# A long convolution with a quantised feed-forward block: other output banks and other orders of work on four engines

## The chip, the cores and the metric

The kernel runs on the 8 cores of one Trainium2 chip. Each core has five engines with a program of their own: TensorE (PE) multiplies matrices, VectorE (DVE), ScalarE (ACT) and GpSimd (POOL) work on rows, SyncE (SP) starts transfers; POOL starts transfers too. Every program is executed in its order, and an instruction waits for counters (semaphores) that others raise. PE writes only to PSUM, eight banks of 2 KB for each of 128 partitions. The time is that of the slowest core, in microseconds (us) of the device.

## The reference

32 sequences of 128 channels and 2048 positions. Each channel is convolved with a kernel that 64 complex modes generate, masked by a length, and each row of 2048 goes through a gated feed-forward block whose activations are rounded to 127 steps per row; the input is added at the end.

```
K = 2 * einsum('hn,hnl->hl', Ct, exp(dtA * l)).real            # kernel of channel h from 64 modes
y = causal_conv(x, K) + x * D[:, None];  y *= (l < length)
def dynamic_quant(v, inv):                                     # per row
    s = max(|v * inv|) / 127;  return round(v * inv / s), s
qg, sg = dynamic_quant(bf16(y), inv_gate);  qu, su = dynamic_quant(bf16(y), inv_up)
gate = (qg @ w_gate.T) * sg * s_wgate;      up = (qu @ w_up.T) * su * s_wup       # 2048 -> 1024
inter = bf16(clip(silu(gate) * up, -10, 10))
qi, si = dynamic_quant(inter, inv_inter)
out = x + (qi @ w_down.T) * si * s_wdown                       # 1024 -> 2048
```

## The kernel before

A core has 16 channels, in four groups of four: four channels of 32 sequences make the 128 rows of a tile for the feed-forward block. The groups go through the same steps, interleaved by hand; group i is named by the first number of a call.

The convolution of a group cuts the 2048 positions into blocks of 128. `high_part` (ACT) and `low_part` (DVE or POOL) split x into two fp16 parts; `make_d`, `high_c` and `low_c` make a table, `turn_b` (PE) couples it with the modes into `b_ps`, `high_b` and `low_b` split that; `states` (PE) sums blocks into states; seven steps of `high_states` (ACT), `low_states` (DVE) and `double` (PE) run along the sequence, each waiting for the one before; `within` and `from_states` (PE) write the result of a channel to one of the two banks of `y_ps`, `y_rows` (ACT) takes it to SBUF.

The feed-forward block of a group: `turn_y` (PE) transposes y into `tp_ps`; `scaled`, `largest`, `scale` (DVE) multiply by inv, find the largest value and the scale, once for the gate (0) and once for up (1); `rounded_gate`, for the first group in two halves `rounded_first` (ACT), and `rounded_up` (POOL) round; `turn_q` (PE) transposes q in halves of 1024, `turned_q` (ACT) takes these to SBUF; `gate_up(m, n)` (PE) has 16 matmuls of 512 columns, n = 0, 1 for the gate and 2, 3 for up; the doublings of the next group are put between its matmuls. Then `gate` (DVE), `silu` (ACT), `weighted` (POOL), `up`, `inner`, `largest_inner`, `scale_inner` (DVE), `rounded_inner` (ACT), `turn_inner` (PE), `turned_inner` (ACT), `down(m, n)` (PE, 8 matmuls for 512 columns), `result` (DVE) and the store (SP).

What shares what: the eight banks are `y_ps` (YY), `s_ps` (SS), `mm_ps` (MM) and `tp_ps`, two each. `qT_ps` names the banks of `turn_q`, `b_ps` those of `turn_b`, `qiT_ps` those of `turn_inner`, `gu_ps` and `dn_ps` those of the products. `spread` copies the scale vectors from one row to all 128 with a matmul, and ACT takes them to SBUF; `scaled(0, 1)` needs the last of them.

Transfers: POOL issues those of the weights (`load_w`, `load_wd`), fp32 in memory and bf16 in SBUF, a megabyte each, in one queue; SP issues x, tables, residuals and stores in another. `gate_up(0, 2)` waits for all four up transfers, `down(0, 0)` for all five of the down weights. The down weights land where the early groups have their tables, so the last three are issued when group 1 is convolved. An x load of group 2 or 3 waits until the slot it goes to is read (`u_lo`, raised by `low_part`).

## Time and profile before

| | before |
|---|---|
| median of 3 runs (lowest, highest) | 215.78 us (215.63, 216.14) |
| profiled execution | 216.79 us |
| its span on the slowest core, number 4 | 215.0 us |
| spans of the 8 cores | 212.2 to 215.0 us |
| busy on core 4: PE, DVE, ACT, POOL | 180.3, 139.6, 91.3, 85.9 us |
| weight loads of PE (beside its matmuls) | 104.9 us |
| read from and written to HBM | 36.24 and 4.22 MB |

The busy time of an engine is a mean over stages with different limits, so the stages are read one by one: where PE stands still, and what released it. Matmuls are pipelined, and the ends of them are modelled; consecutive rows of PE therefore overlap by some tenths. A line number is that of the kernel before; in the kernel after, the same function stands a few lines off.

### The profile page before, as it was taken

How to read it: one execution, taken by the hardware profiler on the slowest of the kernel's cores; microseconds unless marked ns; L12 is line 12 of the kernel's file. 1: busy time of each engine (PE TensorE's matmuls, PEld its weight loads, DVE VectorE, ACT ScalarE, POOL GpSimd, SP SyncE). 2: the span in 40 equal slices, each digit the busy share in tenths (PEclk: the TensorE clock that was granted, in tenths of full speed). 3: DMA queues.
4: the chain of work that ended last, by engine and by line, in shares of the span. 5: the costliest groups of instructions: out<-in, count | busy, mean ns of one | idle time of the engine just before them, and what ended most of it. 6: DMA issues, size and time to landing. Idle time of an engine off the chain costs nothing.

```text
span 215.0 us, 3575 instructions; the slowest of 8 cores (212.2 to 215.0 us)
## 1 busy us (share of the span) xinstructions
PE 180.3 (84%) x1354; PEld 104.9 (49%) x1368; DVE 139.6 (65%) x293; ACT 91.3 (42%) x169; POOL 85.9 (40%) x107
## 2 busy tenths in 40 slices
PE   0999797599806999998668969896989999999980
PEld 0333384267406658944546426654754455544550
DVE  6999994578747231299954998255269957168560
ACT  2498862246644347314459073321730353230200
POOL 7649301302991890440596679000000070040870
PEclk9999999579985999999999999999999999999997
DMA  3999938999999999999992274871002497000475
GB/s 107 156 120 220 188 108 167 193 150 186 138 202 161 224 190 173 170 164 159 172 153 53 82 114 102 167 185 40 5 0 81 95 162 250 2 0 5 106 183 101
DMA packets 14695, 28.11 MB, mean 131 GB/s; under 512 B 1724, under 2 KB 4044, under 8 KB 14422
## 3 DMA queue, kind: packets, MB, share of 16 engines
q0 software_dynamic: 5328, 12.58, 39.2%
q1 hardware_dynamic: 9350, 15.29, 30.3%
q8 instruction: 11, 0.18, 0.3%
q14 instruction: 6, 0.05, 0.1%
HBM read 36.24 MB, written 4.22 MB: 188 GB/s over the span
## 4 chain that ended last, share of the span: by engine, by line
PE 55%; DVE 29%; ACT 8%; issue 4%; DMA 1%; DVEq 0%; ACTq 0%
PE y_ps L1634 9%; PE mm_ps L1634 6%; DVE xs L1258 5%; DVE amax L1265 5%; PE s_ps L1677 4%; PE s_ps L1522 4%; PE y_ps L1557 4%; PE mm_ps L1677 3%; PE y_ps L1677 3%; PE s_ps L1634 3%; PE y_ps L1570 3%; PE mm_ps L1494 3%; PE tp_ps L1605 3%; PE tp_ps L1701 2%; PE s_ps L1534 2%
## 5 line engine op out<-in xcount | busy, mean ns | idle before, releaser
L1634 PE MATMUL y_ps<-wu,qT 128*128 128x512 bf16 x123 | 28.8, 379 | 0.3
L643 POOL TENSOR_SCALAR xs<-xs,rs 128x2048 f32<-128x2048 f32 x4 | 7.9, 1982 | 50.0 <-DVE rs L1274 50.0
L1258 DVE TENSOR_TENSOR xs<-tp_ps,inv_gu 128x1024 f32<-128x1024 bf16 x16 | 18.6, 1215 | 14.0 <-PE tp_ps L1587 11.2
L1634 PE MATMUL mm_ps<-wg,qT 128*128 128x512 bf16 x93 | 20.9, 379 | 0.2
L1132 DVE SCALAR_TENSOR_TENSOR xst<-s_ps,sign,xst 128x128 f16<-128x128 f32 x21 | 7.3, 346 | 19.7 <-ACT xst L734 19.7
L768 ACT ACTIVATE qT<-tp_ps 128x1024 bf16<-128x1024 int16 x16 | 15.5, 1019 | 9.3 <-PE tp_ps L1605 9.2
L1265 DVE TENSOR_REDUCE amax<-xs 128x1 f32<-128x2048 f32 x8 | 18.2, 2276 | 0.1
L734 ACT ACTIVATE xst<-s_ps,sign 128x128 f16<-128x128 f32 x21 | 7.7, 366 | 23.9 <-PE s_ps L1534 19.3
L1634 PEld LDWEIGHTS y_ps<-wu,qT 128*128 128x128 bf16 x128 | 11.7, 97 | 12.3
L1605 PE MATMUL tp_ps<-ident,xs 128*128 128x128 bf16 x128 | 9.3, 231 | 7.8 <-DVE xs L1258 7.8
L1677 PE MATMUL s_ps<-wd,tab_t 128*128 128x512 bf16 (+1 forms) x62 | 13.5, 365 | 1.7 <-DVE xo L1350 1.6
L638 POOL TENSOR_TENSOR q_gate<-q_gate,sw_u 128x512 f32<-128x512 f32 x8 | 10.0, 1276 | 12.0 <-ACT q_gate L775 11.9
L1634 PEld LDWEIGHTS mm_ps<-wg,qT 128*128 128x128 bf16 x96 | 9.2, 98 | 11.0
L1534 PEld LDWEIGHTS s_ps<-xst,lam 128*128 128x128 f16 x216 | 7.5, 97 | 13.2 <-issue 12.3
L745 ACT ACTIVATE y<-y_ps 128x512 bf16<-128x512 f32 x16 | 9.1, 602 | 11.3 <-PE y_ps L1570 11.3
L1534 PE MATMUL s_ps<-xst,lam 128*128 128x32 f16 x216 | 8.3, 178 | 6.5 <-DVE xst L1132 6.4
L1605 PEld LDWEIGHTS tp_ps<-ident,xs 128*128 128x128 bf16 x128 | 8.4, 104 | 9.7 <-DVE xs L1258 8.7
L1557 PE MATMUL y_ps<-u,tab_t 128*128 128x512 f16 x36 | 10.6, 406 | 2.0 <-DVE q_gate L1294 1.6
L1695 PE MATMUL tp_ps<-wd,pick 10*128 10x512 f32 x8 | 7.4, 1072 | 4.9 <-DMA wd<-s_down 4.9
L751 ACT ACTIVATE xs<-xs,rs 128x2048 f32<-128x2048 f32 x3 | 6.0, 1997 | 11.4 <-DVE rs L1274 11.4
L1677 PEld LDWEIGHTS s_ps<-wd,tab_t 128*128 128x128 bf16 x64 | 6.1, 98 | 8.5 <-DVE xo L1350 2.1
L1570 PE MATMUL y_ps<-xst,tab_c 128*128 128x224 f16 x72 | 8.4, 259 | 1.6 <-DVE xst L1132 1.6
(233 smaller groups left out, 387.6 us busy)
## 6 DMA issues: line engine op xcount, KB each, us to landing
wg<-w_gate POOLq DMA_DIRECT2D x4, 1024.0 KB, 17.3
wu<-w_up POOLq DMA_DIRECT2D x4, 1024.0 KB, 27.6
wd<-w_down POOLq DMA_DIRECT2D x3, 1024.0 KB, 20.9
x_stage<-x_conv SPq DMA_DIRECT2D x9, 256.0 KB, 8.5
...
```

The costliest lines, as they stand in the source:

```text
L638: pool.tensor_tensor(out=gate, in0=gate, in1=sw_u[:, part], op=ALU.mult).then_inc(weighed, 1)
L745: act.activation(y[:, :, c, :], y_ps[:, c % 2, :].rearrange("p (i b) -> p i b", b=B), ACT.Copy, scale=1.0 / KSCALE).then_inc(y_ready, 1)
L768: act.activation(qT[:, n // 2, 8 * (n % 2):8 * (n % 2) + 8, :].rearrange("p k t -> p (k t)"), qT_ps[n].bitcast(I16), ACT.Copy).then_inc(qT ...
L1258: last = dve.tensor_tensor(out=xs[:, g, part], in0=tp_ps[:, half, :], in1=inv_gu[:, g, part], op=ALU.mult)
L1265: dve.tensor_reduce(amax[:, g:g + 1], xs[:, g, :], axis=AX.X, op=ALU.max, apply_absolute_value=True).then_inc(amax_ready, 1)
L1522: last = pe.matmul(s_of[g][:, c, 0:SCOLS].rearrange("p (k b) -> p k b", b=B), tab_b[:, c, w, P * odd:P * odd + P], blocks(u_of[g][:, c, v, ...
L1534: last = pe.matmul(s_of[g][:, c, B * n + B:B * n + 2 * B], lam_of[g][:, w, c, :, :].rearrange("p f n -> p (f n)"), xst_of[g][:, v, c, B * ...
L1557: pe.matmul(y_ps[:, s, :], tab_t_g[:, c, 0:P, w], u[:, c, v, :], start=(w == 0 and v == 0), stop=False, skip_group_check=True)
L1570: last = pe.matmul(blocks(y_ps[:, s, :], 2 + odd, STATES), tab_c[:, c, w, P * odd:P * odd + P], xst[:, v, c, :].rearrange("p (k b) -> p k ...
L1605: last = pe.transpose(qT_ps[n][:, P * k:P * k + P], q_of[g][:, P * blk:P * blk + P], ident[:, :])
L1634: last = pe.matmul(gu_ps[m][n], qT[:, g, k, :], w[:, k, 512 * half:512 * half + 512], start=(k == 0), stop=(k == NB - 1))
L1677: last = pe.matmul(dn_ps[m][n][:, 0:width], qiT_of[m % 2][:, k, :], wd[:, k, first:first + width], start=(k == 0), stop=(k == KIN - 1))
```

## The change

The first q of the gate goes to `y_ps` instead of `tp_ps` and no longer waits for `scaled(0, 1)`; `states(1)` comes ahead of it. The turned inner values of group 0 go to `s_ps`, the last `turn_b` to `y_ps`, and the four down products of group 0 have four banks instead of two. Waits follow the banks. The orders on PE, DVE, ACT and POOL are changed as the diff shows. POOL sends all four up transfers right behind the gate ones, and it no longer does `low_part(3, 0)` and `(3, 1)`, which go to DVE.

PE behind the spreads of group 0 (L1701; L1702 after): L1605 (L1609) is `turn_q(0, 0)`, L1522 (L1525) `states(1)`, L1634 (L1635) `gate_up(0, 0)`, L1534 (L1537) a doubling. Before:

```order
L1587 MATMUL tp_ps<-ident,y 128x128 x16
L1701 MATMUL s_ps<-xo,xs 128x512 x4
L1605 MATMUL tp_ps<-ident,xs 128x128 x16
L1522 MATMUL mm_ps<-wd,tab_b 128x224 x24
L1634 MATMUL s_ps<-wg,qT 128x512 x6
L1534 MATMUL mm_ps<-wd 128x32 x12
```

and now:

```order
L1590 MATMUL tp_ps<-ident,y 128x128 x16
L1702 MATMUL s_ps<-xo,xs 128x512 x4
L1525 MATMUL mm_ps<-wd,tab_b 128x224 x24
L1609 MATMUL y_ps<-ident,xs 128x128 x16
L1635 MATMUL s_ps<-wg,qT 128x512 x8
L1537 MATMUL mm_ps<-wd 128x32 x12
```

The 24 matmuls of the states stand ahead of the 16 transposes, which write to y_ps.

PE from the end of group 2's convolution (L1570; L1573) to the states of group 3 (L1522; L1525): L1650 (L1651) is `turn_inner(0)`, L1587 (L1590) `turn_y(2)`, L1634 (L1635) `gate_up(1, 0)` and `(1, 1)`, L1677 (L1678) `down(0, n)`, L1494 (L1497) `turn_b(3)`, L1605 (L1609) a `turn_q`. Before:

```order
L1570 MATMUL y_ps<-xst,tab_c 128x7x32 x6
L1650 MATMUL mm_ps<-ident,q_gate 128x128 x8
L1587 MATMUL tp_ps<-ident,y 128x128 x16
L1634 MATMUL mm_ps<-wg,qT 128x512 x32
L1677 MATMUL s_ps<-wd,tab_t 128x512 x24
L1494 MATMUL mm_ps<-xst,tab_c 128x128 x24
L1677 MATMUL s_ps<-wd,tab_t 128x512 x8
L1605 MATMUL tp_ps<-ident,xs 128x128 x16
L1522 MATMUL s_ps<-u,tab_b 128x224 x24
```

and now:

```order
L1573 MATMUL y_ps<-xst,tab_c 128x7x32 x6
L1609 MATMUL tp_ps<-ident,xs 128x128 x16
L1635 MATMUL mm_ps<-wg,qT 128x512 x16
L1590 MATMUL tp_ps<-ident,y 128x128 x16
L1651 MATMUL s_ps<-ident,q_gate 128x128 x8
L1635 MATMUL mm_ps<-wg,qT 128x512 x16
L1678 MATMUL s_ps<-wd,tab_t 128x512 x16
L1497 MATMUL y_ps<-xst,tab_c 128x128 x24
L1678 MATMUL mm_ps<-wd,tab_t 128x512 x16
L1525 MATMUL s_ps<-u,tab_b 128x224 x24
```

`turn_q(1, 1)` has come behind the convolution, `gate_up(1, 0)` ahead of `turn_y(2)` and `turn_inner(0)`; two of the down products go to mm_ps.

ACT from the rows y of group 2 (L744) to the copy of the turned inner values of group 0 (L780), now: L705 is `high_part(3, c)`, L767 `turned_q(1, 1)`, L762 `rounded_inner(0)`, L718 `high_c(3)`.

```order
L744 ACTIVATE y<-y_ps 128x16x32 x2
L705 ACTIVATE u<-x_stage 128x512 x2
L744 ACTIVATE y<-y_ps 128x16x32 x2
L767 ACTIVATE qT<-tp_ps 128x1024 x2
L762 ACTIVATE q_gate<-q_gate,rs_i 128x1024
L718 ACTIVATE tab_c<-tab_b 128x4x256
L705 ACTIVATE u<-x_stage 128x512 x2
L780 ACTIVATE tab_t<-s_ps 128x512 x2
```

In the kernel before, `turned_inner(0)` (L781 there) stood ahead of `high_c(3)` and of all four `high_part(3, c)`.

The diff, without the parts that only repeat a move shown above:

```diff
-                 mm_ps[:, :, :].rearrange("p a b -> p (a b)"), mm_ps[:, :, :].rearrange("p a b -> p (a b)"))]
+                 mm_ps[:, :, :].rearrange("p a b -> p (a b)"), y_ps[:, :, :].rearrange("p a b -> p (a b)"))]
-        qT_ps = [tp_ps[:, 0, :], tp_ps[:, 1, :]] * 2
+        qT_ps = [[y_bf[:, 0, :], y_bf[:, 1, :], tp_ps[:, 0, :], tp_ps[:, 1, :]]]
+        qT_ps += [[tp_ps[:, 0, :], tp_ps[:, 1, :]] * 2] * (GROUPS - 1)
+        qiT_ps[0] = [s_bf[:, 1024 * half:1024 * half + INNER // 2] for half in range(2)]
-        dn_ps = [SS + SS] + [MM + YY] * (TAIL - 1) + [SS + MM, YY + SS + MM]
+        dn_ps = [SS + MM] + [MM + YY] * (TAIL - 1) + [SS + MM, YY + SS + MM]
 # POOL
-            load_w(1, 0)
+            for k in range(0, NB, 4):
+                load_w(1, k)
             pool.wait_ge(c1_lo, 2)
-            load_w(1, 4)
...
             make_d(2)
-            load_w(1, 8)
-            load_w(1, 12)
...
             weighted(0, 1)
+            make_d(3)
             rounded_up(1)
-            make_d(3)
             coupling(3)
             low_c(3)
-            low_part(3, 0)
-            low_part(3, 1)
+            pool.wait_ge(u_lo, 3 * CPG + 2)
             low_part(3, 2)
 # ACT
             high_states(0, 1)
-            spread(1)
             high_states(0, 2)
             spread(1)
             high_states(0, 3)
+            spread(1)
...
-            spread(3)
+            spread(4)
             rounded_first(0)
             rounded_first(1)
-            spread(1)
             turned_q(0, 0, 0, 1)
+            high_states(1, 0)
             turned_q(0, 0, 1, 2)
             high_c(2)
+            high_states(1, 1)
             high_part(2, 2)
-            high_states(1, 0)
-            high_states(1, 1)
...
+            for n in range(4):
+                high_states(3, n)
             turned_q(2, 0)
-            for n in range(STATES):
+            for n in range(4, STATES):
                 high_states(3, n)
+            turned_q(2, 1)
             y_rows(3, 0)
 # DVE
             rotation(1)
-            low_b(1, 0)
-            low_b(1, 1)
             scaled(0, 0)
+            low_b(1, 0)
+            low_b(1, 1)
             largest(0, 0)
...
             low_states(2, 4)
+            up(0, 1)
+            largest_inner(0, 0)
+            low_states(2, 5)
+            inner(0, 1)
+            low_states(2, 6)
             largest(1, 1)
             scale(1, 1)
-            up(0, 1)
-            low_states(2, 5)
-            largest_inner(0, 0)
-            inner(0, 1)
-            low_states(2, 6)
             largest_inner(0, 1)
             scale_inner(0)
+            low_part(3, 0)
+            low_part(3, 1)
             scaled(2, 0)
             scaled(2, 1)
+            gate(1, 0)
+            gate(1, 1)
+            result(0, 0)
+            result(0, 1)
+            low_b(3, 0)
+            low_b(3, 1)
             largest(2, 0)
             scale(2, 0)
             largest(2, 1)
-            gate(1, 0)
             scale(2, 1)
...
+            up(1, 1)
             low_states(3, 6)
-            up(1, 1)
 # PE
             def turn_q(i, g):
-                pe.wait_ge(xs_ready, 2 * i + 2)
+                if g == 1 or i > 0:
+                    pe.wait_ge(xs_ready, 2 * i + 2)
 # PE, states(3)
-                    pe.wait_ge(o_ready, 4)
+                    pe.wait_ge(o_ready, 2)
 # PE, gate_up
-                elif m == 1 and n == 0:
-                    pe.wait_ge(qiT_sb, 2)
                 elif m == 1 and n == 2:
-                    pe.wait_ge(y_ready, 3 * CPG)
+                    pe.wait_ge(tb_ready, 2 * GROUPS)
 # PE, down
                 if m == 0 and n >= 2:
-                    pe.wait_ge(o_ready, n - 1)
+                    pe.wait_ge(g_scaled, n + 1)
```

## Rows read from the trace of the kernel before

**Rows 1.** Spans of the cores: span, mean granted TensorE clock.

```profile
core 4: 215.0 us, clock 0.963
```

**Rows 2.** Busy us (count) by stretch: PE, PEld, DVE, ACT, POOL; clock, DMA share.

```profile
52.00:92.00 40.00, 31.92 (x328) 23.22 (x328) 17.63 (x27) 20.06 (x34) 24.55 (x21) 0.91 1.05 178
...
66.30:70.80 4.50, 4.50 (x40) 4.26 (x41) 2.24 (x1) 3.40 (x4) 0.00 (x0) 0.67 1.05 190
...
92.00:114.00 22.00, 17.55 (x184) 11.02 (x186) 17.98 (x27) 9.83 (x14) 10.29 (x6) 1.00 0.99 161
114.00:123.00 9.00, 8.25 (x57) 4.39 (x56) 7.04 (x7) 4.06 (x8) 6.41 (x5) 1.00 0.18 49
123.00:158.10 35.10, 29.63 (x288) 19.43 (x289) 18.74 (x35) 15.88 (x25) 8.75 (x7) 1.00 0.45 98
158.10:209.00 50.90, 50.64 (x274) 25.19 (x278) 34.69 (x54) 11.60 (x14) 15.21 (x12) 1.00 0.39 91
```

**Rows 3.** Timeline of PE, 54 to 71 us: start, length, line, what [idle before].

```profile
54.69 3.75 PE L1701 MATMUL s_ps<-xo,xs 128*128 128x512 f32 x8
66.28 1.89 PE L1605 MATMUL tp_ps<-ident,xs 128*128 128x128 bf16 x16 [7.84 <-DVE xs L1258]
...
71.10 1.24 PE L1634 MATMUL s_ps<-wg,qT 128*128 128x512 bf16 x5
```

**Rows 4.** Timeline of DVE and ACT, 58 to 69 us.

```profile
58.39 2.29 DVE L1265 TENSOR_REDUCE amax<-xs 128x1 f32<-128x2048 f32 x1
61.10 2.19 ACT L757 ACTIVATE xs<-xs,rs 128x1024 f32<-128x1024 f32 x2 [2.88 <-DVE rs L1274]
63.87 2.35 DVE L1258 TENSOR_TENSOR xs<-tp_ps,inv_gu 128x1024 f32<-128x1024 bf16 x2 [2.80 <-ACT inv_gu L797]
...
67.35 1.94 ACT L768 ACTIVATE qT<-tp_ps 128x1024 bf16<-128x1024 int16 x2 [3.58 <-PE tp_ps L1605]
```

**Rows 5.** Tile wu, transfers issued from 59 to 64 us.

```profile
L503 POOL DMA_DIRECT2D wu<-w_up x2: 750/776/803, 59.3 to 60.1; - x2
DMA to landing us min/median/max: 25.8/28.7/31.6
```

**Rows 6.** Timeline of PE on core 1, 88 to 94.6 us.

```profile
92.21 1.90 PE L1634 MATMUL y_ps<-wu,qT 128*128 128x512 bf16 x8 [1.05 <-DMA wu<-w_up]
```

**Rows 7.** Timeline of PE, 92 to 159 us.

```profile
92.45 1.67 PE L1634 MATMUL y_ps<-wu,qT 128*128 128x512 bf16 x7
...
109.31 1.32 PE L1570 MATMUL y_ps<-xst,tab_c 128*128 128x224 f16 x12 [1.59 <-DVE xst L1132]
...
123.06 3.62 PE L1677 MATMUL s_ps<-wd,tab_t 128*128 128x512 bf16 x16
...
128.28 1.90 PE L1677 MATMUL s_ps<-wd,tab_t 128*128 128x512 bf16 x7 [1.61 <-DVE xo L1350]
...
134.83 2.47 PE L1522 MATMUL s_ps<-u,tab_b 128*128 128x224 f16 x24 [0.69 <-DVE z_room L1350]
...
149.27 0.81 PE L1557 MATMUL y_ps<-u,tab_t 128*128 128x512 f16 x3 [1.63 <-DVE q_gate L1294]
...
158.10 3.40 PE L1677 MATMUL mm_ps<-wd,tab_t 128*128 128x512 bf16 x15
```

**Rows 8.** Timeline of DVE, 91 to 111 us.

```profile
91.71 2.35 DVE L1258 TENSOR_TENSOR xs<-tp_ps,inv_gu 128x1024 f32<-128x1024 bf16 x2
...
110.13 0.16 DVE L1326 RECIPROCAL rs_i<-sc_i 128x1 f32<-128x1 f32 x1
```

**Rows 9.** Tile x_stage, its transfers over the whole span.

```profile
DMA to landing us min/median/max: 2.9/8.5/16.9
```

**Rows 10.** Tile wd, transfers issued from 86 to 96 us.

```profile
L506 POOL DMA_DIRECT2D wd<-w_down x3: 561/716/764, 89.0 to 90.5; - x3
DMA to landing us min/median/max: 18.7/23.5/26.0
```

**Rows 11.** DMA queues from 100 to 108 us: packets, MB, share of 16 engines.

```profile
q0 software_dynamic: 342, 1.31, 102.1%
```

More of the change, by code:

```diff
@@ L1245, in _ @@
             coupling(1)
[L1246 to L1247 removed]
+            for c in range(CPG):
+                low_part(1, c)
             rotation(1)
[L1249 to L1250 removed]
             def scaled(i, g):
@@ L1400, in _ @@
             largest(2, 1)
-            gate(1, 0)
             scale(2, 1)
-            gate(1, 1)
-            result(0, 0)
-            result(0, 1)
+            low_states(3, 0)
             result(0, 2)
-            low_b(3, 0)
-            low_b(3, 1)
+            low_states(3, 1)
             result(0, 3)
-            for n in range(4):
-                low_states(3, n)
+            low_states(3, 2)
+            low_states(3, 3)
             up(1, 0)
@@ L1771, in _ @@
             convolve(2, 3)
+            turn_q(1, 1)
+            gate_up(1, 0)
+            turn_y(2)
             turn_inner(0)
-            turn_y(2)
-            gate_up(1, 0)
             gate_up(1, 1)
-            for n in range(3):
-                down(0, n)
+            down(0, 0)
+            down(0, 1)
             turn_b(3)
+            down(0, 2)
             down(0, 3)
+            states(3)
+            gate_up(1, 2, {3: (3, 0), 9: (3, 1), 15: (3, 2)})
             turn_q(2, 0)
-            states(3)
-            gate_up(1, 2, {1: (3, 0), 7: (3, 1), 13: (3, 2)})
-            gate_up(1, 3, {3: (3, 3), 11: (3, 4)})
+            gate_up(1, 3, {2: (3, 3), 10: (3, 4)})
+            turn_q(2, 1)
             within(3, 0)
```

40 lines of the change are left out of this document (17 added, 23 removed).

## The prediction

> **What bounds the kernel now.** I read the spans of the cores first, then busy time by stretch, then PE in order of time with the waits in it, and last the landings of the transfers. The slowest core is core 4 with a span of 215.0 us; its profiled execution took 216.79 us, so 1.8 us lie around the span [rows 1]. From 158.1 us to the end PE has 50.64 us of work in 50.9 us [rows 2]: that stretch is PE's own length, and nothing in it is moved by the change. Whatever brings down(1, 0) forward, which starts at 158.10 [rows 7], brings the end forward by as much. Ahead of it lie three stretches.
>
> First, at 58.4 us PE has done its spreads and idles 7.84 us, until turn_q(0, 0) at 66.28 [rows 3]. The reader is to see why it waits for so long although q of the gate was ready early: DVE has the first largest value from 58.39, ACT rounds q from 61.10 to 63.3 and only then copies the last spread row, for which scaled(0, 1) waits 2.80 us [rows 4], and turn_q(0, 0) waits for scaled(0, 1) because both use the same bank.
>
> Second, the up weights. The last two of their four transfers are issued at 59.3 and 60.1 us and take 25.8 and 31.6 us, so the last lands at 91.7 [rows 5]. PE takes its first up matmul at 92.45 [rows 7]: 0.75 us behind the landing. Core 1 comes to that point earlier and there stands waiting for exactly this transfer, 1.05 us, until 92.21 [rows 6]. From 52 to 92 us the DMA engines have a share of 1.05, and 0.99 from 92 to 114 [rows 2]: they are full, and the queue of the weights always has at least one more megabyte behind the one that is landing.
>
> Third, from 92 to 158.1 PE idles (22.0 - 17.55) + (9.0 - 8.25) + (35.1 - 29.63) = 4.45 + 0.75 + 5.47 = 10.67 us [rows 2], in pieces: 1.59 where from_states(2, 0) waits for DVE's low states, 1.61 where down(0, 2) waits for the result that still stands in its bank, 1.63 where within(3, 1) waits for up(1, 1) [rows 7].
>
> **The change part by part.** *Ahead of the up weights.* turn_q(0, 0) now goes to y_ps and no longer waits for scaled(0, 1); states(1) is ahead of it, in the time in which PE idles. Even if nothing before 61.10 gets shorter, its first half can start when ACT has rounded one half, 61.10 + 1.1 = 62.2; with half of a turn (0.45) and half of the 1.94 us in which ACT takes both halves to SBUF, the first gate matmul starts near 63.7 instead of 71.10 [rows 3, 4]: 7.4 us earlier, and more by what the new orders in group 0 yield. The gate weights, ahead of all up ones in the queue, I take as landed by then. So PE would reach the first up matmul at 92.45 - 7.4 = 85.0 or before. But its weights are not there. Sending all up transfers at 38 us instead of two of them at 59 us puts them behind the same megabytes in the same queue, and the engines had no free share in which to take them sooner [rows 2]. I take the landing as unchanged, 91.7. Of everything gained up to here 92.45 - 91.7 = 0.75 us is left on the path. This also covers the risk on that side: an x load or a POOL step that comes 6 us late changes nothing.
>
> *What the wait is worth.* While PE stands from about 85 to 91.7, DVE goes on: scaled(1, 0) (2.35, behind 91.7 now [rows 8]) and largest(1, 0) (2.29, as the first one [rows 4]) are done before. These 4.6 us are what the doublings of group 2 waited for, and the 4.45 us of the first stretch go, except for 0.35 (while DVE does up(0, 0) and scaled(1, 1), 3.0 us and a low state, PE has 13 matmuls and a doubling) and 0.5 in two smaller waits. Against it stands the clock. After the idle time up to 66.28 PE had a granted clock of 0.67 in the mean of 66.3 to 70.8, partly its lower level of 1.2 GHz [rows 2]: 4.5 x 0.33 = 1.5 us of work lost. I charge 1.5; the ends are 0 and 3.5, the latter if all 16 matmuls of gate_up(0, 2) ran at half rate (seven take 1.67 us at the full clock [rows 7], 16 some 3.5).
>
> *From turn_q(1, 1) to down(0, 0).* gate_up(1, 0) is now ahead of turn_y(2) and turn_inner(0), so PE has work while ACT rounds and copies. The next wait is the new one: on ACT turned_inner(0) is now behind high_part(3, 2) and high_part(3, 3). Their x rows are only sent when DVE has done low_part(3, 0) and (3, 1), which now stand behind scale_inner(0): now scale_inner(0) ends at 110.3, 17.8 us behind the first up matmul [rows 7, 8]; DVE's head start of 4.6 us is used up by the clock, by largest(1, 1) that is now ahead of it (2.3) and by the handovers between, so I keep 17.8 and add 0.65 for each low part: requests 18.5 and 19.1 us after the landing of the up weights, with the down weights still running (in before they land until 90.5 + 26.0 = 116.5, 24.8 us after it [rows 10]). Loads of this size took 2.9 to 16.9 us, 8.5 in the median [rows 9]; with 8.5 and some 1.3 more for the second it lands at 29.0, the copy (0.6) and half of turned_inner (0.5) end at 30.1. PE's own way from the first up matmul to down(0, 0) is 123.06 - 92.45 = 30.6 us now [rows 7], less 5.2 idle, plus 1.5 of clock and 0.85 of waits: 27.8. The wait is 2.3 us. Ends: 0 (loads of 2.9 us) and 10 (of 16.9).
> The Trainium skill, DMA: Bandwidth & Descriptors, section Queues, rings and completion order, says that each DMA engine takes turns between the queues that have work, a packet each. By that rule, a load of 128 rows, eight for each engine, would wait for eight packets of weights: 342 of them took 8 us on 16 engines [rows 11], 0.37 us each, so 3.0 us on top of the 2.9 of an undisturbed load. The second load would then land at 28.2 instead of 29.0 and the sum be 0.8 us lower; the trace's 8.5 us is what I use.
>
> *From down(0, 0) to down(1, 0).* A bank for each down product takes the 1.61 us; states(3), which waits for two results instead of four, loses its 0.69; up(1, 1) ahead of low_states(3, 6) takes the 1.63 [rows 7]. What is late next: low_states(3, 0) behind both largest of group 2 (0.35), y_rows(3, 0) behind turned_q(2, 1) on ACT (0.7), and small ones, 0.5 in all. POOL's make_d(3) moves ahead of rounded_up(1): it runs while PE waits for the up weights, so it costs nothing; without that cover its three operations would hold turn_q(1, 1) by up to 6.8 us.
>
> *The sum.* -0.75 (landing) - 10.67 (idle) + 1.5 (clock) + (0.35 + 0.5) + 2.3 + (0.35 + 0.7 + 0.5) = -5.2 us. Against the profiled execution 216.8 - 5.2 = 211.6; it lies 1.0 above the median of 215.78, so the median becomes 210.6 us. By the ends of the two unknown costs alone (clock 0 to 3.5, the wait for x 0 to 10) it is 206.8 to 220.3.
>
> **The rivals.** *A: the up weights land earlier.* For it: nothing but the earlier issue. Against it: the share of 1.05. If they came before PE, the next wall is the down weights at 116.5: down(0, 0) could start there instead of at 91.7 + 30.1 = 121.8, 5.3 us more: 205.3.
>
> *B: the idle time mostly returns.* The 4.7 us of new waits (0.85, 2.3, 1.55) were worked out along four engines, and each handover adds some tenths that I can't see. If half as much again or nearly twice as much comes back (7 to 9) and the clock takes 1.5, the gain is 10.67 + 0.75 - 1.5 less 7 to 9, 0.9 to 2.9 us: 212.9 to 214.9.
>
> *C, slower: the x loads hold turned_inner(0).* The place is ACT's order, high_part(3, 2) and (3, 3) ahead of turned_inner(0), with loads that are asked for late and into full engines. At the 16.9 us that one such load took [rows 9], and 1.3 more for the second, it lands at 37.4, down(0, 0) starts at 38.5 instead of 30.1, and the idle PE pays the clock once more (1.5): 210.6 + 8.4 + 1.5 = 220.5. It decides from about 13.5 us per load (8.5 + 5.2). Against it: that load had two more of the same queue ahead of it, and the weights end soon after the request, whereupon loads take 2.9.
>
> *D: the change doesn't bring PE forward.* If the first gate matmul came no earlier (a wait that replaces the one on scaled(0, 1)), DVE's head start is gone too, and only the part behind down(0, 0) is left, 1.6 + 0.7 + 1.6 less 1.55 of new waits: some 2.4 us, less 2.3 for the x loads: 215.7, no change.
>
> **How the numbers follow.** The forecast 0.58, with a range of its own of 207.5 to 212.5; A 0.10; B 0.18; C 0.08; D 0.06. The measurement can tell about 0.2%, 0.4 us. Faster than 215.35: forecast, A, B and a little of D, 0.87; no change: most of D, 0.04; slower: C and the worst of B, 0.09. For eight in ten I take 205.0 to 214.5: it holds the forecast's cases and most of A and B, and leaves C and D out.
>
> **What would show it.** In the profile after, the first gate matmul stands near 60 to 64 us, PE waits 5 to 10 us for the DMA of w_up ahead of its first up matmul, and that one starts at 91 to 92 us at the lower clock: if it starts clearly earlier, A is right and the step on the full engines is wrong. scaled(1, 0) and largest(1, 0) lie before it. Behind it down(0, 0) starts some 30 us and down(1, 0) some 60 us later; a wait of ACT at L706 for x_stage of more than a few us just ahead of turned_inner(0) speaks for C. From down(1, 0) to the end the distance should be what it is now. If PE does not wait for w_up at all and yet starts there at 92, D is what happened.

## The result, and the profile after

The kernel after takes 208.00 us (median of 4 runs, 207.21 to 208.15), the kernel before beside it 215.96 us (215.63 to 216.21): a ratio of 0.9625, 95% interval 0.9596 to 0.9653. The prediction was 210.6 us, in a range of 205.0 to 214.5. The profiled execution of after took 207.96 us. Ratios here and below compare only executions in which neither half of the chip ran at a lower clock than the other; of one kernel, largest(1, 1) back, two such executions stand, and no ratio.

The slowest core is now core 5 (span, mean granted clock of TensorE), beside [rows 1]:

```profile
core 5: 206.2 us, clock 0.975
```

Busy time by stretch on core 5 (PE, PEld, DVE, ACT, POOL; then granted clock, DMA share, GB/s), beside [rows 2]. The stretches begin at the first up matmul (91.75), at turn_q(1, 1) (109.9), down(0, 0) (120.24) and down(1, 0) (150.7):

```profile
52.00:91.75 39.75, 27.53 (x288) 19.05 (x287) 18.34 (x28) 16.52 (x28) 27.59 (x22) 0.91 1.06 179
91.75:95.20 3.45, 3.45 (x21) 1.46 (x22) 0.00 (x0) 0.00 (x0) 0.00 (x0) 0.59 1.07 154
91.75:109.90 18.15, 17.43 (x156) 10.13 (x156) 12.70 (x22) 8.36 (x13) 1.97 (x1) 0.92 1.05 168
109.90:120.24 10.34, 9.35 (x74) 5.33 (x73) 7.16 (x8) 6.32 (x9) 5.88 (x5) 1.00 0.79 171
120.24:150.70 30.46, 29.22 (x288) 19.11 (x289) 20.39 (x37) 14.86 (x24) 7.55 (x7) 1.00 0.34 88
150.70:201.80 51.10, 51.10 (x283) 25.28 (x280) 34.91 (x54) 11.62 (x15) 15.16 (x12) 1.00 0.29 91
```

The timeline of PE on core 5 (start, length, line, what, idle time before it and its releaser), beside [rows 3, 7]: turn_q(0, 0) in two halves, the first gate matmul, the first up matmul, double(2, 3), down(0, 0), double(3, 0), within(3, 2), down(1, 0):

```profile
56.42 0.62 PE L1609 MATMUL y_ps<-ident,xs 128*128 128x128 bf16 x8 [1.07 <-ACT xs L756]
57.46 0.62 PE L1609 MATMUL y_ps<-ident,xs 128*128 128x128 bf16 x8 [0.42 <-ACT xs L756]
59.55 2.75 PE L1635 MATMUL s_ps<-wg,qT 128*128 128x512 bf16 x8 [1.47 <-DMA wg<-w_gate]
...
91.75 3.29 PE L1635 MATMUL y_ps<-wu,qT 128*128 128x512 bf16 x8 [8.92 <-DMA wu<-w_up]
...
100.55 0.45 PE L1537 MATMUL s_ps<-xst,lam 128*128 128x32 f16 x12 [0.39 <-DVE xst L1133]
...
120.24 3.61 PE L1678 MATMUL s_ps<-wd,tab_t 128*128 128x512 bf16 x16 [0.99 <-ACT tab_t L780]
...
132.12 0.45 PE L1537 MATMUL s_ps<-xst,lam 128*128 128x32 f16 x12 [0.30 <-DVE xst L1133]
...
145.85 0.81 PE L1560 MATMUL y_ps<-u,tab_t 128*128 128x512 f16 x3 [0.69 <-ACT y L744]
...
150.71 1.46 PE L1678 MATMUL mm_ps<-wd,tab_t 128*128 128x512 bf16 x6
```

On DVE (core 5), the product of inner(0, 1) and low_part(3, 0) and (3, 1); on ACT, the copies of the last x rows, ahead of turned_inner(0); and what the transfers of these rows took (tile x_stage, 95 to 125 us), beside [rows 9]:

```profile
104.21 0.69 DVE L1304 TENSOR_TENSOR q_gate<-q_gate,inv_i 128x512 f32<-128x512 bf16 x1
...
108.72 3.11 DVE L1182 TENSOR_TENSOR u<-x_stage,u 128x512 f16<-128x512 f32 x2
```

```profile
118.31 1.30 ACT L705 ACTIVATE u<-x_stage 128x512 f16<-128x512 f32 x2 [3.81 <-DMA x_stage<-x_conv]
119.52 1.07 ACT L780 ACTIVATE tab_t<-s_ps 128x512 bf16<-128x512 int16 x2
```

```profile
DMA to landing us min/median/max: 7.1/7.5/7.9
```

What to see: PE comes to the up weights at 82.8 and stands 8.92 us for their transfer (their landing is called the wall below); the first up matmul is only 0.70 us earlier than in before (92.45). From there to down(1, 0) it is 58.96 us instead of 65.65, and PE idles (18.15 - 17.43) + (10.34 - 9.35) + (30.46 - 29.22) = 2.95 us there instead of 10.67. From down(1, 0) to PE's end hardly anything moved (51.0 us before, 51.2 after). Of the 8.8 us by which the span is shorter, 0.70 lie at the landing and 6.69 behind it; 1.62 lie behind PE's last matmul (5.90 us before, 4.28 after), where the last nine stores took 4.1 us to land (median, profiled execution) in before and 2.6 in after.

### The profile page after: what moved, and what is told of

It reads as the page before. It is cut to its first block, busy times and chain, and to the rows that moved or that the text cites. A ratio compares the mean times of both kernels' runs of the same rounds, so it can differ in the third digit from the quotient of the medians.

```text
span 206.2 us, 3588 instructions; the slowest of 8 cores (203.1 to 206.2 us)
## 1 busy us (share of the span) xinstructions
PE 179.8 (87%) x1368; PEld 103.0 (50%) x1368; DVE 140.6 (68%) x295; ACT 91.4 (44%) x169; POOL 82.7 (40%) x105
## 3 DMA queue, kind: packets, MB, share of 16 engines
HBM read 36.24 MB, written 4.22 MB: 196 GB/s over the span
## 4 chain that ended last, share of the span: by engine, by line
PE 46%; DVE 23%; DMA 18%; another core or an unknown queue 4%; ACT 3%; issue 3%; POOL 0%; SPq 0%
PE y_ps L1635 12%; DMA wg<-w_gate 11%; PE mm_ps L1635 7%; PE s_ps L1678 5%; DMA x_stage<-x_conv 3%; PE mm_ps L1678 3%; PE y_ps L1678 3%; DVE amax L1262 3%; PE s_ps L1635 3%; DMA tab_t<-kpad 3%; PE tp_ps L1609 2%; PE y_ps L1560 2%; DVE u L1182 2%; PE y_ps L1573 2%
## 5 line engine op out<-in xcount | busy, mean ns | idle before, releaser
L1635 PE MATMUL y_ps<-wu,qT 128*128 128x512 bf16 x128 | 31.0, 392 | 8.9 <-DMA wu<-w_up 8.9
L1635 PEld LDWEIGHTS y_ps<-wu,qT 128*128 128x128 bf16 x128 | 12.1, 100 | 22.2 <-DMA wu<-w_up 9.0
L1635 PE MATMUL mm_ps<-wg,qT 128*128 128x512 bf16 x96 | 21.4, 379 | 0.0
L767 ACT ACTIVATE qT<-tp_ps 128x1024 bf16<-128x1024 int16 x14 | 13.7, 1020 | 4.2 <-PE tp_ps L1609 4.0
L1635 PEld LDWEIGHTS mm_ps<-wg,qT 128*128 128x128 bf16 x96 | 9.3, 98 | 10.6
L744 ACT ACTIVATE y<-y_ps 128x512 bf16<-128x512 f32 x16 | 9.2, 599 | 6.7 <-PE y_ps L1573 6.7
L1678 PE MATMUL mm_ps<-wd,tab_t 128*128 128x512 bf16 (+1 forms) x56 | 12.0, 364 | 0.0
L1537 PEld LDWEIGHTS s_ps<-xst,lam 128*128 128x128 f16 x216 | 7.2, 96 | 7.8 <-issue 6.2
L1678 PE MATMUL s_ps<-wd,tab_t 128*128 128x512 bf16 (+1 forms) x48 | 10.0, 361 | 1.0 <-ACT tab_t L780 1.0
L1635 PE MATMUL s_ps<-wg,qT 128*128 128x512 bf16 x32 | 9.2, 434 | 1.5 <-DMA wg<-w_gate 1.5
L1560 PE MATMUL y_ps<-u,tab_t 128*128 128x512 f16 x36 | 9.7, 378 | 0.9 <-ACT y L744 0.9
L1537 PE MATMUL s_ps<-xst,lam 128*128 128x32 f16 x216 | 8.1, 176 | 1.7 <-DVE xst L1133 1.4
L505 POOL DMA_DIRECT2D wg<-w_gate x4 | 3.3, 836 | 14.8 <-DMA tab_t<-kpad 14.2
L705 ACT ACTIVATE u<-x_stage 128x512 f16<-128x512 f32 x9 | 5.4, 624 | 8.4 <-DMA x_stage<-x_conv 8.3
```

Of the source, the lines that this page charges most:

```text
L744: act.activation(y[:, :, c, :], y_ps[:, c % 2, :].rearrange("p (i b) -> p i b", b=B), ACT.Copy, scale=1.0 / KSCALE).then_inc(y_ready, 1)
L767: act.activation(qT[:, n // 2, 8 * (n % 2):8 * (n % 2) + 8, :].rearrange("p k t -> p (k t)"), qT_ps[i][n].bitcast(I16), ACT.Copy).then_inc ...
L1537: last = pe.matmul(s_of[g][:, c, B * n + B:B * n + 2 * B], lam_of[g][:, w, c, :, :].rearrange("p f n -> p (f n)"), xst_of[g][:, v, c, B * ...
L1560: pe.matmul(y_ps[:, s, :], tab_t_g[:, c, 0:P, w], u[:, c, v, :], start=(w == 0 and v == 0), stop=False, skip_group_check=True)
L1635: last = pe.matmul(gu_ps[m][n], qT[:, g, k, :], w[:, k, 512 * half:512 * half + 512], start=(k == 0), stop=(k == NB - 1))
L1678: last = pe.matmul(dn_ps[m][n][:, 0:width], qiT_of[m % 2][:, k, :], wd[:, k, first:first + width], start=(k == 0), stop=(k == KIN - 1))
```

## The experiments

How they are read: the landing of the up weights differs by some us between cores and executions whatever the kernel, so a median says less about an order than the distance from the first up matmul to what follows. The table has means over the 8 cores of the profiled execution of each kernel, read from each core's timeline of PE (the first up matmul, and from it to down(0, 0) and down(1, 0)).

| kernel | time, median | first up matmul | to down(0, 0) | to down(1, 0) |
|---|---|---|---|---|
| before | 215.96 | 91.8 | 30.6 | 65.5 |
| after | 208.00 | 90.3 | 28.3 | 58.8 |
| front alone | 216.52 | 90.5 | 31.8 | 66.7 |
| without the front | 208.04 | 91.5 | 27.3 | 58.1 |
| up transfers late | 207.93 | 89.8 | 28.1 | 58.6 |
| half of the up weights | 197.34 | 81.0 | 26.7 | 57.3 |
| matmuls in the wait | 210.31 | 91.0 | 28.6 | 60.1 |
| turned_inner first | 209.72 | 91.6 | 27.8 | 58.3 |
| gate transfer early | 208.77 | 90.2 | 27.6 | 58.2 |
| largest(1, 1) back | 212.12, 213.30 | 92.1 | 30.9 | 61.5 |
| largest(1, 1) alone | 215.66 | 91.5 | 30.7 | 64.9 |
| banks back | 217.58 | 92.2 | 28.0 | 66.3 |
| loads late | 208.01 | 87.7 | 29.3 | 60.1 |
| both last ideas | 207.98 | 86.6 | 27.7 | 60.0 |

The kernel before, run beside each of them, took 216.0 to 216.5 us. Kernels whose program is the same up to the landing, such as after, turned_inner first and banks back, have it at 90.3, 91.6 and 92.2: 2 us of a difference of medians can be that alone.

**The front alone**, put into the kernel before: first q in y_ps, states(1) ahead of turn_q(0, 0), the early orders of ACT and DVE.

```
-            turn_q(0, 0)
             states(1)
+            turn_q(0, 0)
-                pe.wait_ge(xs_ready, 2 * i + 2)
+                if g == 1 or i > 0:
+                    pe.wait_ge(xs_ready, 2 * i + 2)
```

> The kernel before with the front alone: first q into the output's banks, states(1) ahead of turn_q(0, 0), the early orders of ACT and DVE; everything behind it and the up transfers as before. Theory (the front brings PE to the wall early; there 0.75 us are kept, the 4.45 us of idle time before down(0, 0) mostly go because DVE is ahead, 1.5 us go to the clock): 212 to 213.5 us, with a wait for w_up of 7 to 9 us. Rival 1 (the wall swallows it all): 215 to 216 us. Rival 2 (the whole gain is in the front): 208 to 209 us.

Measured: 216.52 us, a ratio of 1.0025 to before (0.9997 to 1.0053). This is rival 1, a little above its 215 to 216: the wall swallows it all. PE on core 5 does come early and waits 8.50 us, DVE is ahead, and the idle time behind the wall is there all the same. PE, its granted clock behind the wall, and DVE and POOL around the second idle time:

```profile
91.09 3.60 PE L1633 MATMUL y_ps<-wu,qT 128*128 128x512 bf16 x8 [8.50 <-DMA wu<-w_up]
...
105.41 0.45 PE L1532 MATMUL s_ps<-xst,lam 128*128 128x32 f16 x12 [1.62 <-DVE xst L1132]
109.32 1.32 PE L1568 MATMUL y_ps<-xst,tab_c 128*128 128x224 f16 x12 [1.59 <-DVE xst L1132]
```

```profile
91.10:95.00 3.90, 3.90 (x21) 1.65 (x22) 0.00 (x0) 0.00 (x0) 0.00 (x0) 0.50 1.06 154
```

```profile
95.44 0.35 DVE L1132 SCALAR_TENSOR_TENSOR xst<-s_ps,sign,xst 128x128 f16<-128x128 f32 x1 [8.35 <-ACT xst L735]
...
101.66 2.28 DVE L1261 TENSOR_REDUCE amax<-xs 128x1 f32<-128x2048 f32 x1
...
104.92 0.34 DVE L1132 SCALAR_TENSOR_TENSOR xst<-s_ps,sign,xst 128x128 f16<-128x128 f32 x1
...
106.74 2.27 DVE L1303 TENSOR_TENSOR q_gate<-q_gate,inv_i 128x512 f32<-128x512 bf16 x1
108.93 0.34 DVE L1132 SCALAR_TENSOR_TENSOR xst<-s_ps,sign,xst 128x128 f16<-128x128 f32 x1
```

```profile
106.37 2.09 POOL L608 TENSOR_TENSOR tab_b<-z_room 128x1024 f32<-128x1024 f32 x1
```

Here the two large waits ahead of down(0, 0), one of them in [rows 7], show their causes; both stand on all eight cores, and in before with the same lengths. DVE idles 8.35 us at the wall: its head start is real, but what comes behind the wall begins with up(0, 0), and on DVE largest(1, 1) (2.28 us at 101.66) stands ahead of low_states(2, 5) (104.92): the wait of 1.62. Then inner(0, 1)'s product takes 2.27 us instead of the 0.69 us that it takes in the kernel after, 1.58 more, because POOL is in make_d(3) (106.37 to 108.46) and DVE's step ends just behind it: the wait of 1.59. The Trainium skill, SBUF — State Buffer, section Who interferes with whom, says that a DVE instruction with both inputs in SBUF is blocked for the whole of a GpSimd instruction that reads SBUF, if that came first; these two rows agree.

**Without the front**: the kernel after with turn_q(0, 0), states(1) and the early orders as before (the diff above the other way round).

> The changed kernel with the front undone: turn_q(0, 0) waits again for the bank of the spread rows and the early orders are the old ones; orders behind the up weights, banks of the down products and early up transfers stay. Theory: PE comes to the first up matmul at about 92 us without a real wait, keeps the full clock, but DVE has no head start; the part behind down(0, 0) gains its 2 to 4 us and the stretch ahead of it little: 211 to 213 us. Rival (the head start of DVE is needed for every gain): 214.5 to 216 us.

Measured: 208.04 us, 0.9614 (0.9569 to 0.9660); no one's number: the theory, the prediction's own, wanted 211 to 213. The two large waits are gone on all eight cores. On core 2 PE comes to the first up matmul without any wait, DVE has no head start, and the stretch behind it has no large wait either (on cores 0, 1, 3 and 5 it waits 1.1 to 2.3 us for ACT ahead of down(0, 0)):

```profile
91.42 1.89 PE L1636 MATMUL y_ps<-wu,qT 128*128 128x512 bf16 x8
...
99.67 0.45 PE L1539 MATMUL s_ps<-xst,lam 128*128 128x32 f16 x12 [0.37 <-DVE xst L1133]
...
118.20 2.10 PE L1679 MATMUL s_ps<-wd,tab_t 128*128 128x512 bf16 x9
```

So the front is worth next to nothing: PE wins 1.2 us at the landing (in the means, 91.5 against 90.3), the way to down(1, 0) is 0.7 us longer (PE that stood 8 us starts at a clock of 0.5 to 0.6), and the medians are 208.00 and 208.04. The gain is in the orders and banks behind the landing.

**largest(1, 1) back**: one DVE step of the kernel after at its old place.

```
             low_states(2, 4)
+            largest(1, 1)
+            scale(1, 1)
             up(0, 1)
...
             low_states(2, 6)
-            largest(1, 1)
-            scale(1, 1)
```

> The changed kernel with one DVE step back at its old place: largest(1, 1) and scale(1, 1), 2.6 us of DVE, ahead of up(0, 1) instead of behind low_states(2, 6). Theory, formed from the two halves of the change (the front alone left waits of 1.62 and 1.59 us between 104 and 109 us, the back alone had none there): this step is what the 4.45 us of idle time ahead of down(0, 0) hung on, not DVE's head start at the wall; PE waits about 3 us there again, 210.5 us. Rival, the prediction's own (the head start covers it): 208.0 +- 0.5.

Measured: 212.12 and 213.30 us; the way to down(1, 0) is 2.7 us longer (61.5 against 58.8), and the first up matmul stood 1.8 us later in this execution, which no order behind it can do. That makes some 212.5, above the theory's 210.5. PE on core 5, which stood 9.29 us at the landing, waits again where theory said, 2.40 or 2.41 us on every core:

```profile
93.94 3.59 PE L1635 MATMUL y_ps<-wu,qT 128*128 128x512 bf16 x8 [9.29 <-DMA wu<-w_up]
...
109.18 0.48 PE L1537 MATMUL s_ps<-xst,lam 128*128 128x32 f16 x12 [2.41 <-DVE xst L1133]
```

The second large wait does not come back on any core: with make_d(3) at its new place, inner(0, 1)'s product takes 0.69 us.

**largest(1, 1) alone**: the same step moved in the kernel before, with turn_q(1, 1) behind convolve(2, 3) on PE and turned_q(1, 1) behind y_rows(2, 3) on ACT.

```
             low_states(2, 4)
-            largest(1, 1)
-            scale(1, 1)
             up(0, 1)
-            low_states(2, 5)
             largest_inner(0, 0)
+            low_states(2, 5)
             inner(0, 1)
             low_states(2, 6)
+            largest(1, 1)
+            scale(1, 1)
```

> The kernel before with one step of the change alone: largest(1, 1) and scale(1, 1) behind low_states(2, 6) on DVE, with what hangs on it (turn_q(1, 1) behind convolve(2, 3) on PE, turned_q(1, 1) behind y_rows(2, 3) on ACT). Theory (formed from the runs so far: putting this step back cost the changed kernel waits of 2.4 us ahead of down(0, 0)): the idle times of 1.6 and 1.6 us between 104 and 110 us go, the time is 213 us. Rival (the gain needs the other orders too, since turn_q(1, 1), now later, makes PE wait ahead of gate_up(1, 0)): 215 to 216.5 us.

Measured: 215.66 us, 0.9951 (0.9926 to 0.9977): faster by 1 us, not 3. On every core the two waits shrink to one of 1.04, and others appear, as the rival had it: turn_inner(0) and turn_y(2) now wait for ACT, whose order is still the old one, and behind these waits (114.5 to 123 us, core 5) the granted clock is 0.81, where it was 1.00 in before.

```profile
103.93 0.45 PE L1534 MATMUL s_ps<-xst,lam 128*128 128x32 f16 x12 [1.04 <-DVE xst L1132]
...
111.74 0.62 PE L1650 MATMUL mm_ps<-ident,q_gate 128*128 128x128 bf16 x8 [0.77 <-ACT q_gate L763]
113.66 1.32 PE L1587 MATMUL tp_ps<-ident,y 128*128 128x128 bf16 x16 [1.30 <-ACT qT L768]
```

DVE and POOL on core 5 show that this one step also ends the meeting of the two engines:

```profile
104.18 0.69 DVE L1307 TENSOR_TENSOR q_gate<-q_gate,inv_i 128x512 f32<-128x512 bf16 x1
```

```profile
109.79 1.92 POOL L607 TENSOR_TENSOR tab_b<-z_room 128x1024 f32<-128x1024 f32 x1
```

make_d(3) stands at its old place, behind rounded_up(1); but that waits for scale(1, 1), which now comes later, so make_d(3) begins 5 us behind inner(0, 1)'s product. Either move, that of largest(1, 1) or that of make_d(3), ends the second large wait; the first one ends with that of largest(1, 1) alone.

**Banks back**: the kernel after with two banks for the four first down products.

```
-        dn_ps = [SS + MM] + [MM + YY] * (TAIL - 1) + [SS + MM, YY + SS + MM]
+        dn_ps = [SS + SS] + [MM + YY] * (TAIL - 1) + [SS + MM, YY + SS + MM]
...
-                    pe.wait_ge(g_scaled, n + 1)
+                    pe.wait_ge(o_ready, n - 1)
...
-                    pe.wait_ge(o_ready, 2)
+                    pe.wait_ge(o_ready, 4)
...
-            low_states(3, 0)
             result(0, 2)
-            low_states(3, 1)
             result(0, 3)
-            low_states(3, 2)
-            low_states(3, 3)
+            for n in range(4):
+                low_states(3, n)
```

The first wait is that of down(0, 2) and (0, 3), the second that of states(3).

> The changed kernel with the four first down products in two banks again, as before: down(0, 2) waits for result(0, 0), states(3) for all four results, and DVE does result(0, 2) and (0, 3) ahead of low_states(3, 0). Theory (the prediction's sum): the 1.61 us ahead of down(0, 2) and the 0.69 us ahead of states(3) come back, 210.0 to 210.5 us. Rival (with results moved forward on DVE, result(0, 0) is done by the time that PE comes to down(0, 2) and the banks are worth little): 208.0 to 208.7.

Measured: 217.58 us, 1.0050 (1.0020 to 1.0079) of before: half a per cent slower than before, far from both numbers expected, and 7.5 us longer from the first up matmul to down(1, 0) than after (66.3 against 58.8). down(0, 2) hardly waits, as the rival had it; but states(3) waits 5.90 us for result(0, 3), which on DVE stands behind both largest of group 2 (4.5 us) and both their scales, on every core, and then runs at the lower clock:

```profile
135.52 4.20 PE L1523 MATMUL s_ps<-u,tab_b 128*128 128x224 f16 x24 [5.90 <-DVE z_room L1347]
```

```profile
135.50:139.00 3.50, 3.48 (x19) 2.86 (x20) 0.00 (x0) 0.00 (x0) 0.00 (x0) 0.50 0.69 218
```

```profile
127.46 2.27 DVE L1262 TENSOR_REDUCE amax<-xs 128x1 f32<-128x2048 f32 x1
...
130.04 2.27 DVE L1262 TENSOR_REDUCE amax<-xs 128x1 f32<-128x2048 f32 x1
...
134.77 0.69 DVE L1347 TENSOR_TENSOR z_room<-s_ps,z_room 128x512 f32<-128x512 f32 x1
```

The banks are thus more than the 1.61 and 0.69 us that waited for them in before: they let the new order put the largest of group 2 between the first two results and the last two. New orders and new banks are one piece; this kernel has half of it and is the slowest of all.

**Up transfers late**: the kernel after with the last three of the four issued at their old places.

```
-            for k in range(0, NB, 4):
-                load_w(1, k)
+            load_w(1, 0)
             pool.wait_ge(c1_lo, 2)
+            load_w(1, 4)
...
             make_d(2)
+            load_w(1, 8)
+            load_w(1, 12)
```

> The changed kernel, but with the second, third and fourth up transfer issued where the kernel before issues them (the last two about 20 us later). Theory (the DMA engines are full, so the moment of the issue does not move the landing): PE still waits some 8 us for the up weights, they land at 91 to 92 us on most cores, and the time is that of the changed kernel, 208.0 us +- 0.5. Rival (sending them early is what brought the landing of the first cores forward): the first up matmul 1 to 2 us later on the mean of the cores, 209 to 210 us.

Measured: 207.93 us, 0.9614 (0.9572 to 0.9657), the first up matmul at 89.8 in the mean against 90.3: the moment of the issue is worth nothing, as the theory said.

**Half of the up weights**: two of the four transfers; the up projection uses the first half of these weights twice, so the other half is left out.

```
-            for k in range(0, NB, 4):
+            for k in range(0, NB // 2, 4):
                 load_w(1, k)
...
-                                     w[:, k, 512 * half:512 * half + 512], start=(k == 0), stop=(k == NB - 1))
+                                     w[:, k if g == 0 else k % (NB // 2), 512 * half:512 * half + 512], start=(k == 0), stop=(k == NB - 1))
```

> The changed kernel with two of the four up transfers only; the up projection uses the first half of the up weights twice, with the same matmuls, so half of these weights is left out. Theory (the landing of the up weights is the wall that sets everything behind it): 4 MB of the DMA engines' stream go, some 14 us, so PE does not stand before the first up matmul (about 83 us instead of 91.8), no lower clock there, the down weights come 14 us earlier too; the end comes 8 to 9 us sooner less some 1 to 2 us of waits for DVE, which loses the head start that it has now: 199 to 202 us. Rival (DVE, ACT and POOL set the pace behind the wall, and the wall only covers it): the waits move behind the first up matmul and the time stays at 205 to 208 us.

Measured: 197.34 us, below the theory's 199 to 202. The kernel reads 4.2 MB less from memory (32.04 against 36.24), 2.1 MB as they land in bf16, and the up weights land at 76.0 us in the mean of the cores instead of 90.1 (tile wu: the last issue and the longest time to landing): the 14 us that were expected. PE has no wait for these weights on any core, its clock behind them (core 5 below) is 1.00, and the way to down(1, 0) is 1.5 us shorter than in after.

```profile
82.48:109.27 26.79, 25.54 (x235) 15.04 (x231) 23.10 (x33) 15.29 (x23) 16.41 (x11) 1.00 0.86 157
```
The landing is the wall: without it down(1, 0) comes 10.8 us earlier, (90.3 - 81.0) + 1.5. (The transfers behind it come earlier too: PE waits for no x rows ahead of down(0, 0) here.)

**Matmuls in the wait**: 32 matmuls of 512 columns into an unused bank ahead of gate_up(0, 2).

```
+            for _ in range(32):
+                pe.matmul(mm_ps[:, 1, :], ident16[:, :], u0[:, 0, 0, :], start=True, stop=True, skip_group_check=True)
             gate_up(0, 2, {7: (2, 1)})
```

> The changed kernel with 32 matmuls into an unused bank ahead of the first up matmul, while PE waits for the up weights (some 7 us of work whose result nobody reads). Theory (the idle PE pays 1.4 us for the lower clock behind the wall): granted clock 1.0 in the first microseconds behind the landing, 1.2 us less: 206.8 us. Rival (behind the wall DVE and the x loads set the pace, so the lower clock is hidden): 208.0 +- 0.4. If the extra work reaches past the landing, that much comes back.

Measured: 210.31 us, 0.9701 (0.9641 to 0.9760), slower than after and than both numbers expected. The clock behind the wall is 1.00, and it helps nobody: PE on core 5 comes to down(0, 0) earlier, waits 4.15 us there for ACT, that is for the last x rows (their loads took 10.0 and 10.3 us here), and pays for the clock behind that wait instead. On seven of the cores PE waits there, 0.3 to 4.2 us.

```profile
91.50:95.00 3.50, 3.46 (x27) 1.77 (x28) 0.35 (x1) 1.23 (x2) 0.00 (x0) 1.00 1.04 153
...
121.80:126.00 4.20, 4.20 (x13) 1.55 (x14) 0.68 (x1) 1.38 (x3) 3.86 (x4) 0.61 0.00 0
```

```profile
121.80 5.20 PE L1678 MATMUL s_ps<-wd,tab_t 128*128 128x512 bf16 x16 [4.15 <-ACT tab_t L780]
```

**turned_inner first**: the kernel after with turned_inner(0) ahead of high_part(3, 2) and (3, 3) on ACT.

```
+            turned_inner(0)
             high_part(3, 2)
             high_part(3, 3)
-            turned_inner(0)
```

> The changed kernel with turned_inner(0) ahead of high_part(3, 2) and (3, 3) on ACT, so that it stands behind no x load. Theory: the 0.5 to 1.2 us by which PE waits for ACT ahead of down(0, 0) go, and what is late next (the down weights, 118.1 us on core 5, turn_y(2)'s own end) keeps little: 207.0 us. Rival (high_part(3, 2), now later, holds states(3) and the time comes back there): 208.0.

Measured: 209.72 us, 0.9684 (0.9633 to 0.9734), above both numbers expected. The median is no gain, with a first up matmul 1.3 us later in the mean; counted from there, down(0, 0) and down(1, 0) come 0.5 us earlier, and no core's PE waits for ACT ahead of down(0, 0). Half of the 1.0 us expected.

**Gate transfer early**: the third gate transfer issued ahead of POOL's wait for tt_in[0], to fill the stretch in which the DMA engines run dry.

```
+            load_w(0, 8)
             pool.wait_ge(tt_in[0], 16)
-            load_w(0, 8)
             load_w(0, 12)
```

> The changed kernel with the third gate transfer issued ahead of POOL's wait for the table tt_in[0] instead of behind it, so that it fills the stretch of 24 to 37 us in which the DMA engines of the changed kernel run dry. Theory (the engines' throughput sets the landing of the up weights): every weight transfer behind it moves forward by 4 to 6 us; the wall at 86 to 88 us, the time 203 to 204.5 us. Rival 1 (the tables and x loads are held by it, and PE's front comes later by as much): 207 to 209 us. Rival 2 (the up weights are held by something else than throughput): wall unchanged, 208.0.

Measured: 208.77 us, 0.9632 (0.9582 to 0.9683), the first up matmul at 90.2 in the mean, as in after. By stretch, first after, then this kernel, both on core 5:

```profile
24.00:30.00 6.00, 4.62 (x61) 3.91 (x62) 5.90 (x13) 4.10 (x9) 0.00 (x0) 1.00 0.39 108
30.00:37.00 7.00, 6.43 (x70) 4.02 (x67) 6.02 (x13) 3.84 (x9) 0.04 (x1) 1.00 0.58 105
37.00:50.00 13.00, 12.76 (x131) 8.70 (x131) 10.69 (x20) 8.02 (x16) 5.62 (x7) 1.00 1.05 173
```

```profile
24.00:30.00 6.00, 4.67 (x63) 4.03 (x63) 5.90 (x13) 4.10 (x9) 0.00 (x0) 1.00 1.03 195
30.00:37.00 7.00, 6.43 (x69) 3.89 (x66) 6.12 (x13) 3.82 (x9) 0.00 (x0) 1.00 0.65 110
37.00:50.00 13.00, 10.26 (x86) 6.33 (x86) 7.73 (x15) 5.41 (x11) 3.70 (x5) 0.87 0.97 179
```

The stretch of 24 to 30 us fills (DMA share 0.39 and 1.03), the next one stays half empty, and PE is less busy behind it (10.26 of 13 us instead of 12.76, at a clock of 0.87): the front comes later, as rival 1 had it, and the first up matmul of the eight cores stays in the mean where it was, as rival 2 had it.

**Loads late**: x rows of group 3 sent when the up weights have landed, the residual's first quarters behind scaled(2, 1).

```
-            residual(0, 0)
-            residual(0, 1)
+            sp.wait_ge(w_in[1], 16 * (NB // 4))
             for c in range(CPG):
                 load_x(3, c)
+            sp.wait_ge(xs_ready, 6)
+            residual(0, 0)
+            residual(0, 1)
```

> The changed kernel with 1 MB of loads taken out of the stream ahead of the up weights: the x rows of group 3 are sent when the up weights have landed, and the residual's first two quarters when DVE has done scaled(2, 1). Theory (what lands the up weights is the bytes ahead of them, 1 MB in about 6 us; the moment of the issue is not): the first up matmul 5 to 6 us earlier, at 84 to 86 us, a wait of 1 to 3 us there instead of 7.5 to 9.4, down(0, 0) 4 to 7 us earlier; 201.5 to 204 us. Rival 1 (the weights' second wall: the down weights and the last x rows land at 117 to 118 us whatever the order): down(0, 0) not before 117 us, 206 to 207.5 us. Rival 2 (the x rows or the residual come late in their new place): a wait of ACT or DVE for them, 207 to 210 us.

Measured: 208.01 us, 0.9621 (0.9580 to 0.9662). The landing moves, by 2.6 us in the mean and not by 5 to 6, and 1.0 of it comes back ahead of down(0, 0), where ACT (core 0 below) waits for the last x rows. down(0, 0) stands at 117.0 in the mean, as rival 1 had it; the time, and ACT's wait for x rows, are rival 2's. The down weights hold nothing: they land 1.7 to 2.1 us ahead of down(0, 0), and on every core it is ACT for which PE waits there, 0.5 to 1.8 us.

```profile
116.37 1.15 ACT L707 ACTIVATE u<-x_stage 128x512 f16<-128x512 f32 x2 [4.73 <-DMA x_stage<-x_conv]
```

**Both last ideas together**: the diffs of loads late and of turned_inner first in one kernel.

> The last experiment's late loads (x rows of group 3 behind the landing of the up weights, the residual's first two quarters behind scaled(2, 1)) together with turned_inner(0) ahead of high_part(3, 2) and (3, 3) on ACT. Theory (the late loads moved the first up matmul forward by 2.6 us in the mean of the cores, and ACT's wait for the last x rows, 3 to 4.7 us ahead of turned_inner(0), gave 1.1 us of it back; out of that order it can't): no wait of PE for ACT ahead of down(0, 0), which stands 27 to 28 us behind the first up matmul and within 1.5 us of the landing of the last down weights; 206.5 us, faster than both. Rival (the down weights, landing at 113 to 116 us, or the handovers behind them hold what follows): 207.5 to 208.5, no better than the changed kernel.

Measured: 207.98 us (median of 6), 0.9595 (0.9561 to 0.9629): no better than after. down(0, 0) comes 4.3 us earlier in the mean (86.6 + 27.7 against 90.3 + 28.3), as expected; but from there to down(1, 0) it is now 32.3 us instead of 30.5, up to 34.2 on core 4, since the residual comes late: DVE waits for it on all eight cores, 1.0 to 2.8 us (DVE and PE on core 4):

```profile
121.41 0.69 DVE L1349 TENSOR_TENSOR xo<-s_ps,xo 128x512 f32<-128x512 f32 x1 [2.81 <-DMA xo<-x_tok]
```

```profile
130.23 0.48 PE L1539 MATMUL s_ps<-xst,lam 128*128 128x32 f16 x12 [2.12 <-DVE xst L1135]
```

Six of the 8 cores end at 199.2 to 202.9 us, the two with the longest waits at 205.5 and 206.4, and the slowest sets the time. The down weights are close to a second wall here: on cores 2, 3 and 7 they land within 0.2 us of down(0, 0), and PE waits for them once, 0.19 us. No kernel of these that computes everything beats the kernel after.

## Why the prediction was right, and where it was not

The direction was right, the measured time lies in the range, and the gain lies where it was forecast, behind the landing; one cause was wrong, and several sizes.

- *The up weights land unchanged* (92.45 to 91.7): right, 91.75. That the early issue is worth nothing was shown by issuing them late (207.93 us). The first up matmul fell by 1.4 us in the mean of the cores: 0.7 of it are the landing (90.8 and 90.1 in the mean), the rest comes from cores that without the early front came to it after the landing.
- *The front*: PE came to the gate early, as forecast (59.55; 60 to 64 was expected). A step of it missed: the gate weights were taken as landed by then, and PE waits 1.47 us for them.
- *DVE's head start takes the 4.45 us ahead of down(0, 0)*: this step failed. The idle time went (0.72 is left), but not for that reason. With the head start and the old orders, the waits of 1.62 and 1.59 us stay (front alone); without it and with the new orders they are gone (without the front). What took them is largest(1, 1) behind low_states(2, 6): that step alone, in the kernel before, ends both of them (1.04 us come in their place), and put back it costs 2.41 us again. That the 4.45 us went all the same is luck: another part of the same change did it. The prediction asked of make_d(3) only what its move may cost, and missed that in before DVE pays 1.58 us for meeting it. Rival D, by which nothing is gained without the head start, falls with it (208.04 us where D had 215.7).
- *The clock*, +1.5: 3.45 us at 0.59, that is 3.45 x 0.41 = 1.4 us. Its size is right, its weight is not: with it cured, PE waited for the x rows instead (matmuls in the wait).
- *The x loads hold turned_inner(0)*, 2.3 us: 0.99 on core 5, with four of the cores at 0.6 to 1.0 and the others at nothing; taking turned_inner out of that order gave 0.5. The place was right, the price half of it or less. The second load was to land 29.0 us behind the up weights; its copy begins at 118.31 + 0.65 = 119.0, 27.2 us behind them. The requests went at 110.4 and 111.9 us, 18.7 and 20.2 behind the landing (18.5 and 19.1 forecast): the two low parts took 1.52 and 1.66 us on DVE, both beside a POOL instruction, instead of 0.65 (1.29 for the two in largest(1, 1) back, where POOL is idle). The rule of the Trainium skill (DMA: Bandwidth & Descriptors, Queues, rings and completion order) by which each engine takes turns between its queues had made such a load 5.9 us, an estimate; the loads took 7.9 and 7.1 us, between that and the 8.5 that was used. (The 28.2 beside it does not follow: 19.1 + 5.9 + 1.3 + 1.1 is 27.4, ahead of PE's own 27.8, and the sum would be 2.3 lower instead of 0.8.)
- *The other new waits*: 0.35 for double(2, 3) became 0.39; 0.5 became 0.33; 1.55 behind down(0, 0) became 1.24. With the x loads, 4.7 us forecast and 2.95 measured.
- *A bank for each down product*, 1.61 + 0.69: gone as forecast. That the new order of DVE hangs on these banks, so that without them 7.5 us are lost (banks back), was not seen.
- *The sum*: forecast -5.2 us against the profiled execution, measured -8.83. Of the 3.6 us between, 1.75 are the new waits, 0.5 the busy time behind the landing (1.0 longer instead of 1.5), and 1.6 the stores at the end, which no step of the change touches; why they land sooner was not looked into. The medians fell by 7.96.
- *Rival A* (weights land earlier) did not happen. What it would have met is shown by loads late: PE waits for ACT and the last x rows, and the down weights land some 2 us ahead of down(0, 0). *B and C* did not happen.
